# Edge rows and edge index built inside the node-logit stage, and another order of loads and index copies in the edge-logit loop

## What was changed

The work of `unit_rows` and of the first `rows_to_edges` moves into rounds of the `node_logits` pipeline (VectorE, TensorE, SyncE, GpSimd), and both stages go. The plan takes the last destination of each group straight from the input instead of from the padded copy, its steps on SyncE (store and reload of the tile list) stand some rounds apart, the indirect gathers of both lists stand at round boundaries, and the weights are loaded by ScalarE's queue. The matmul of the node logits has its operands swapped (8 x 128 out instead of 128 x 8), two tiles are copied at once into `aT`, and after the last tile 49 transposes bring the logits to nodes by partition; `as_d` is stored once, with row p x 49 + t for node t x 128 + p, instead of a tile at a time. In `gather_logits` SyncE loads the source parts (`lob`, `hib`) ahead of `dlb`, and the index lists `ix` of the gathers are copied by GpSimd one chunk ahead into four buffers, instead of by a DMA into two.

```diff
-                        def weights(n, j):
-                            if isinstance(n, int) and n * S + j == 0:
-                                for h in range(H):
...
                             if step == 1:
+                                sp.dma_start(hi[:, 0:E // GE], a["dst"][0:E // GE * GE].rearrange("(g e) -> e g", e=GE)[GE - 1:GE]).then_inc(hi_in, 16)
+                            elif step == 4:
                                 for flat, name in zip(tables, ("src", "dst")):
                                     sp.dma_start(flat[0:E], a[name]).then_inc(edges_in, 16)
-                            elif step == 2:
+                            elif step == 5:
                                 sp.wait_ge(pad_set, 2)
                                 for k, flat in enumerate(tables):
                                     sp.dma_start(flat[E:NG * GE].rearrange("(a e) -> a e", a=1), padv[:, k]).then_inc(edges_in, 16)
-                            elif step == 3:
-                                sp.wait_ge(edges_in, 64)
-                                sp.dma_start(hi, dst_d[:, GE - 1:GE].rearrange("g e -> e g")).then_inc(hi_in, 16)
-                            elif step == 2 * S - 1:
-                                sp.wait_ge(gidx, 1)
-                                sp.dma_start(tile_d.rearrange("(c p) -> p c", p=CP), ti).then_inc(tile_out, 16)
-                                sp.wait_ge(tile_out, 16)
-                                sp.dma_start(trow[0:1, 3:3 + U], tile_d.rearrange("(a u) -> a u", a=1)).then_inc(tile_in, 16)
-                                sp.dma_start(trow0[:], tile_d.rearrange("(a u) -> a u", a=1)).then_inc(tile_in, 16)
-                        pipeline(sp, S, NT, [(0, load), (0, weights), (0, plan)])
...
+                        def store_tiles():
+                            sp.wait_ge(gidx, 1)
+                            sp.dma_start(tile_d.rearrange("(c p) -> p c", p=CP), ti).then_inc(tile_out, 16)
+
+                        def load_tiles():
+                            sp.wait_ge(tile_out, 16)
+                            sp.dma_start(trow[0:1, 3:3 + U], tile_d.rearrange("(a u) -> a u", a=1)).then_inc(tile_in, 16)
+                            sp.dma_start(trow0[:], tile_d.rearrange("(a u) -> a u", a=1)).then_inc(tile_in, 16)
+
+                        def store_source_rows():
+                            sp.wait_ge(rows_b, 2)
+                            sp.dma_start(lob_d.rearrange("(q p) e -> p q e", p=CP), loRb).then_inc(rows_out, 16)
+                            sp.dma_start(hib_d.rearrange("(q p) e -> p q e", p=CP), hiRb).then_inc(rows_out, 16)
+
+                        def store_destination_rows():
+                            sp.wait_ge(rows_b, 3)
+                            sp.dma_start(dlb_d.rearrange("(q p) e -> p q e", p=CP), dlRb).then_inc(rows_out, 16)
+                        pipeline(sp, S, NT, [(0, load), (0, plan)],
+                                 [(4, (), store_tiles), (5, (), load_tiles), (7, (), store_source_rows), (9, (), store_destination_rows)])
+                        sp.wait_ge(for_store, 1)
+                        sp.dma_start(as_d.rearrange("(p t) e -> p (t e)", p=P), aS).then_inc(stored, 16)
                         sp.wait_ge(tile_in, 32)
+                        sp.wait_ge(rows_out, 48)
+                        sp.wait_ge(stored, 16)
 
                     @block.vector
...
+                            if step_of(n, j) in (1, 2):
                                 dve.wait_ge(w_in, 16 * H)
                                 dve.wait_ge(att_in, 32)
-                                for s in range(2):
...
                                 dve.wait_ge(hi_in, 16)
...
+                            elif step == 7:
...
+                        def source_rows():
+                            dve.wait_ge(rows_in, 16 * NC)
+                            nc.vector.tensor_scalar(loR, srcRi, P - 1, None, ALU.bitwise_and).then_inc(lo_steps, 1)
+                            dve.wait_ge(lo_steps, 1)
+                            nc.vector.tensor_copy(loRb, loR).then_inc(rows_b, 1)
+                            dve.wait_ge(rows_b, 1)
+                            nc.vector.tensor_scalar(loR, srcRi, 7, None, ALU.arith_shift_right).then_inc(lo_steps, 1)
+                            dve.wait_ge(lo_steps, 2)
+                            nc.vector.tensor_copy(hiRb, loR).then_inc(rows_b, 1)
+
+                        def source_index():
+                            dve.wait_ge(rows_b, 2)
+                            nc.vector.tensor_scalar(srcR, loRb, float(NT), None, ALU.mult).then_inc(index_ready, 1)
+                            dve.wait_ge(index_ready, 1)
+                            nc.vector.tensor_tensor(srcR, srcR, hiRb, ALU.add).then_inc(index_ready, 1)
+                            dve.wait_ge(dst_rows_in, 16 * NC)
+                            nc.vector.tensor_copy(dstR[:], dstRi).then_inc(rows_f, 1)
+
+                        def destination_rows():
+                            dve.wait_ge(keys, 8 + NC)
+                            dve.wait_ge(rows_f, 1)
+                            for q in range(NC):
+                                nc.vector.tensor_scalar(dlR[:, q], dstR[:, q], tbase[:, q:q + 1], None, ALU.subtract).then_inc(rows_f, 1)
+                            dve.wait_ge(rows_f, 1 + NC)
+                            nc.vector.tensor_copy(dlRb, dlR[:]).then_inc(rows_b, 1)
+
+                        def groups():
+                            dve.wait_ge(unit_iota, 1)
...
+                            nc.vector.tensor_scalar_add(tilef, uidxf, 1.0).then_inc(group_steps, 1)
...
+                        def edge_index():
+                            for k in range(2):
+                                dve.wait_ge(turned, k + 1)
+                                nc.vector.tensor_copy(srcE[:].rearrange("p (u k) -> p k u", k=2)[:, k], pt[:, k, 0:U]).then_inc(copied, 1)
+                        pipeline(dve, S, NT, [(0, stats), (1, normalise), (0, fold), (0, plan)],
+                                 [(5, (), source_rows), (6, (), source_index), (7, (), destination_rows), (8, (), edge_index), (9, (), groups)])
+                        dve.wait_ge(logits_turned, 1)
+                        nc.vector.tensor_copy(aS.rearrange("p (t e) -> p t e", e=H), psB[:, 0:NT * 2 * H].rearrange("p (t e) -> p t e", e=2 * H)[:, :, 0:H]).then_inc(for_store, 1)
+                        dve.wait_ge(group_steps, 7)
+                        dve.wait_ge(copied, 2)
 
...
+                            nc.gpsimd.memset(hi[:, E // GE:NG], NP - 1).then_inc(hi_end, 1)
                         nc.gpsimd.memset(padv[:, 0], 0).then_inc(pad_set, 1)
...
-                            if step == 5:
...
                                 nc.gpsimd.partition_broadcast(key, key1, P).then_inc(key_b, 1)
-                            elif step in (2 * S - 1, NT - 1):
-                                pool.wait_ge(gidx, 2)
-                                rows, table = (dstRi, dst_d) if step == NT - 1 else (srcRi, src_d)
-                                for q in range(NC):
-                                    pool.indirect_dma_start(rows[:, q], None, table, bass.IndirectOffsetOnAxis(ap=gc[:, q:q + 1], axis=0)
-                                                            ).then_inc(rows_in, 16)
-                        pipeline(pool, S, NT, [(0, deviation), (0, plan)])
-                        pool.wait_ge(rows_in, 32 * NC)
+
+                        def source_rows():
+                            pool.wait_ge(edges_in, 64)
+                            pool.wait_ge(gidx, 2)
+                            for q in range(NC):
+                                pool.indirect_dma_start(srcRi[:, q], None, src_d, bass.IndirectOffsetOnAxis(ap=gc[:, q:q + 1], axis=0)
+                                                        ).then_inc(rows_in, 16)
+
+                        def destination_rows():
+                            for q in range(NC):
+                                pool.indirect_dma_start(dstRi[:, q], None, dst_d, bass.IndirectOffsetOnAxis(ap=gc[:, q:q + 1], axis=0)
+                                                        ).then_inc(dst_rows_in, 16)
+                        pipeline(pool, S, NT, [(0, deviation), (0, plan)], [(3, (), source_rows), (4, (), destination_rows)])
...
+                            if j % 2 == 0:
+                                reused(pe, kept[j // 2], n, n)
                             for k in range(KD):
-                                last = nc.tensor.matmul(psA[:, j % 2, 0:2 * H], xT[:, j, k * P:(k + 1) * P], wa[:, k], start=(k == 0), stop=(k == KD - 1))
+                                last = nc.tensor.matmul(psA[:, j // 2, (j % 2) * P:(j % 2 + 1) * P], wa[:, k], xT[:, j, k * P:(k + 1) * P],
+                                                        start=(k == 0), stop=(k == KD - 1))
...
+                        def turn_index():
+                            pe.wait_ge(index_ready, 2)
```

(130 more changed lines are left out.)

8 lines of the change are left out of this document (2 added, 6 removed).

## The computation

```python
def _layernorm(x, axis=-1, eps=1e-05):
    m = jnp.mean(x, axis=axis, keepdims=True)
    v = jnp.var(x, axis=axis, keepdims=True)
    return (x - m) / jnp.sqrt(v + eps)

edge_index = jnp.stack([src, dst])            # dst is sorted
# inside the graph layer, x is layernorm(x), 4 heads of 128
xp = jnp.einsum('ni,hio->hno', x, Wh)
a_src = jnp.einsum('hno,ho->hn', xp, att_src)
a_dst = jnp.einsum('hno,ho->hn', xp, att_dst)
e = a_src[:, src] + a_dst[:, dst]
e = jnp.where(e > 0, e, NEG_SLOPE * e)
alpha = jax.vmap(lambda l: _segment_softmax(l, dst, N))(e)
out_h = jax.vmap(lambda a, m: jax.ops.segment_sum(a[:, None] * m, dst, num_segments=N))(alpha, xp[:, src])
# then the output projection, the residual and the routed feed-forward layer
```

## The kernel as it stood

| what | value |
|---|---|
| time, median of 3 runs | 2895.94 us (2895.91 to 2902.8) |
| the profiled execution: its time / its span | 2888.48 us / 2886.8 us |
| mean granted TensorE clock | 0.955 |
| busy PE / DVE / ACT / POOL, share of the span | 85% / 65% / 45% / 56% |
| window 80 to 100 us: PE, DVE, ACT, POOL busy of 20 us; DMA share | 20.00, 13.20, 6.11, 6.68; 0.85 |
| window 180 to 200 us: PE, DVE, ACT, POOL busy of 20 us; DMA share | 1.78, 8.58, 0.00, 0.77; 0.22 |
| window 460 to 500 us: PE, DVE, ACT, POOL busy of 40 us; DMA share | 32.87, 28.25, 27.11, 25.10; 0.71 |
| window 540 to 580 us, in which the edge-logit loop ends: ACT busy of 40 us | 16.66 |
| indirect gathers of the edge-logit loop (L541) | 232, mean 956 ns, some 0.30 us of issue between them |
| first matmul of the edge-logit loop | at 205.42 us |

### Profiler output for the unedited kernel

The page is one execution under the profiler, slowest core; times in us unless marked ns, Lnnn a source line. Parts: engine busy times, 40 slices in busy tenths (PEclk is TensorE's granted clock), DMA queues, the critical chain, the costliest instruction groups (busy, mean ns, idle before and its releaser), DMA issues. The chain is left out here.

```text
span 2886.8 us, 64672 instructions
## 1 busy us (share of the span) xinstructions
PE 2440.1 (85%) x16588; PEld 1975.0 (68%) x16589; DVE 1886.0 (65%) x4502; ACT 1311.5 (45%) x3101; POOL 1617.2 (56%) x1670
## 2 busy tenths in 40 slices
PE   3957887779888888888888888869999984999998
PEld 3947777734478888888888888835555543777776
DVE  4646767793498778777777777748777764333332
ACT  1326666501355555555555555524444432444444
POOL 2325666521167777777777777711343435666665
PEclk9999999989989999999999999979999997999999
DMA  4846667547367777777777777744455523976775
GB/s 128 223 123 202 214 202 220 165 103 159 112 185 203 202 205 203 204 200 203 201 200 202 203 202 202 203 129 149 123 148 131 145 75 99 220 153 114 128 133 99
DMA packets 312509, 484.59 MB, mean 168 GB/s; under 512 B 147807, under 2 KB 162191, under 8 KB 312386
## 3 DMA queue, kind: packets, MB, share of 16 engines
q0 software_dynamic: 107280, 287.55, 39.3%
q1 hardware_dynamic: 174784, 156.08, 20.4%
q10 hardware_dynamic: 30342, 39.70, 3.9%
HBM read 404.31 MB, written 83.31 MB: 169 GB/s over the span
## 5 line engine op out<-in xcount | busy, mean ns | idle before, releaser
L910 POOL DMA_INDIRECT g<-xp_d,ix x832 | 826.4, 993 | 263.9 <-issue 208.3
L1009 PE MATMUL psO<-g,wh 128*128 x5568 | 715.4, 279 | 0.0
L1009 PEld LDWEIGHTS psO<-g,wh 128*128 128x128 f32 x5568 | 679.6, 196 | 0.0
L1005 PE MATMUL psO<-first,onehot 128*128 128x137 f32 x1856 | 322.2, 297 | 158.8 <-ACT first L984 156.6
L984 ACT ACTIVATE first<-g,first 128x128 f32 x928 | 319.1, 391 | 280.6 <-SPq L891 274.1
L980 ACT ACTIVATE wh<-onehot,first 128x128 f32<-128x128 f32 x928 | 316.7, 388 | 217.3 <-DVE onehot L941 114.7
L1005 PEld LDWEIGHTS psO<-first,onehot 128*128 128x128 f32 x1856 | 256.6, 196 | 194.5 <-ACT first L984 185.8
L944 DVE TENSOR_TENSOR wh<-onehot,first 128x512 f32<-128x512 f32 x464 | 321.5, 693 | 48.2
L606 PE MATMUL psV<-t,loT 128*128 128x196 bf16 x2088 | 264.2, 259 | 82.5 <-DVE acc L578 64.4
L961 DVE TENSOR_TENSOR acc<-acc,psO 128x265 f32 x464 | 197.3, 425 | 171.0 <-PE psO L1009 156.1
L541 POOL DMA_INDIRECT gs<-as_d,ixC x232 | 221.7, 956 | 150.0 <-DMA ixC<-srcE 88.6
(11 more groups left out here) (272 smaller groups left out, 3634.8 us busy)
## 6 DMA issues: line engine op xcount, KB each, us to landing
x10E<-dlb_d SPq DMA_DIRECT2D x58, 512.0 KB
lob<-lob_d SPq DMA_DIRECT2D x58, 384.0 KB
hib<-hib_d SPq DMA_DIRECT2D x58, 384.0 KB
g<-xp_d,ix POOLq DMA_INDIRECT x832, 3.7
xT_d<-xT ACTq DMA_DIRECT2D x49, 256.0 KB, 4.9
x10E<-xT_d POOLq DMA_DIRECT2D x49, 256.0 KB
xp_d<-x10E ACTq DMA_DIRECT2D x49, 256.0 KB
xpF<-xp_d SPq DMA_DIRECT2D x49, 256.0 KB
```

The costliest lines, as they stand in the source:

```text
L910: pool.indirect_dma_start(g[:, s, k].rearrange("p h o -> p (h o)"), None, xp_d, bass.IndirectOffsetOnAxis(ap=ix[:, s, k:k + 1], axis=0)).t ...
L1005: nc.tensor.matmul(psO[:, s % 4, 0, 0:HD + 9], onehot[:, w, k], first[:, w, k], start=(k == 0), stop=(k == UT - 1))
L1009: last = nc.tensor.matmul(psO[:, s % 4, bank, at:at + HD], wh[:, w, k, h - 1], g[:, bass.ds(slot_of, 1), k, h].rearrange("p a o -> p (a o) ...
```

## A guess before measuring

The prediction bounded the loop by GpSimd's gathers plus list copy and the node stage by TensorE and DMA near their limit. Savings of 15 + 3 + 11 + 29 = 58 us gave 2838 us, range 2808 to 2866 us.

## On the chip

The edit saved 2.9% of the run time.

| | before | changed |
|---|---|---|
| time, median | 2896.79 us (4 runs) | 2810.30 us (2806.43 to 2811.89, 4 runs) |
| ratio | | 0.9711, 95% interval 0.969 to 0.9732 |
| profiled execution: time / span | 2888.48 / 2886.8 us | 2810.09 / 2808.4 us |
| busy PE / DVE / ACT / POOL | 85 / 65 / 45 / 56% | 85 / 68 / 47 / 58% |

A forecast was written before the change was run, and what follows sets the result against it.

The forecast's parts named there:

- the stream of node tiles: Node-logit stage: spreading the plan's waits returns about 15 us, weights on another queue and no early edge-table wait perhaps 3.
- the stretch up to the loop: From the node stage's last copy to the next stage's start: 27 us falls to about 16, returning 11 us.
- I take 5.7 us a chunk: 58 x 0.5 = 29 us less.: Loop of edge logits: 6.2 us a chunk falls to 5.7 over 58 chunks, 29 us less.
- its own floor, 5.4 us: Loop of edge logits, lists copied by GpSimd: four gathers of 1.25 us plus the copy, 5.4 us a chunk.
- Both queue behind SyncE's wait for older gathers: Loop of edge logits: GpSimd's 81.0 us wait for index lists and VectorE's 90.5 us for parts follow SyncE's wait.
- Spreading these waits over rounds should return about 15 us: Node-logit stage: SyncE's plan waits, which stop x loads, are spread over rounds; about 15 us returned.
- 3 more at the start: Node-logit stage: weights on another queue and no early wait for the edge tables return perhaps 3 us.
- Swapping the sum's operands [...] moves little: Node-logit matmul: still 128 columns to load or stream, TensorE and DMA near their limit at 2.45 us a tile.
- The way to slower: Streamed columns not overlapping weight loads cost 39 us, gathers' landing still paces the loop; about 2906 us, chance of slower 0.03.

## Looking back

### Why the forecast named the right direction, and where its terms failed

The main cause of the gain (2896.79 to 2810.30 us, 86.5 us less) is that SyncE no longer waits, inside the loop of edge logits, for gathers two chunks old before it issues the next loads. Put alone into the old kernel, the new loop took 2840.82 us against 2896.69, 55.9 us less; with the index lists alone given back to SyncE's DMA, with two buffers and that wait, the changed kernel took 2860.35 us against 2810.30, 50 us more. The stretch between the node stage and the loop gave another 19.4 us in the traces, and the stream of node tiles at most 6 us.

- Forecast: 2838 us, in 2808 to 2866. Measured: 2810.30 us, at the fast edge. The direction was right; the three terms, 18 us for the stream of node tiles, 11 us for the stretch up to the loop and 29 us for the loop, measured 1.9, 19.4 and 63.6 us in the traces. Two terms were too small by 43 us together and one too large by 16 us, so it is in part luck that the sum stayed in the range.
- "I take 5.7 us a chunk: 58 x 0.5 = 29 us less." This is the loop of edge logits, and the term was mis-sized, at less than half. The loop went from 360.6 us to 297.0, from 6.2 to 5.1 us a chunk, though the wait that the forecast named was the right one. The forecast padded its own floor, 5.4 us, because ScalarE takes a gather's result nearly 5 us after GpSimd has finished and only two result buffers exist. But with two buffers GpSimd has a whole chunk of its own, 5.08 us, between the end of a gather and the moment when it needs that buffer again: the landing fits in. In the changed kernel GpSimd waited for ScalarE's copy of the result 2.7 us in all. The floor was high too: the list's copy, 0.19 us, fits largely into a gap that stood between the gathers anyway, so a cycle is 5.08 us and not 5.4.
- "Both queue behind SyncE's wait for older gathers", said of VectorE's wait for the source parts and GpSimd's for its index lists. Right, and it is most of the loop's story. In the run with the lists loaded by DMA into two buffers and the wait put back the loop took 344.9 us, 47.9 of the 63.6 us that it had gained; SyncE issued nothing from 301.35 to 305.43 us, VectorE waited 58.3 us for the parts and GpSimd 64.1 us for its lists. Lists still loaded by DMA, but into four buffers and behind a wait for gathers four chunks old, gave 2812.04 us, so neither the DMA of the list nor its place behind 1.28 MB of rows was the cost. Putting the destination rows first again gave 2809.41 us, so once the lists are copied the order does not matter either. The last 15.7 us of the loop came with the new order and a looser wait for the destination rows; no run takes them apart while SyncE's wait stands.
- "Spreading these waits over rounds should return about 15 us", and 3 more at the start: this is the plan's work beside the stream of node tiles. This step failed: 1.9 us came, at most 6 by another trace with the old stage (last input at 165.29 us). It looked at the waits that the change takes out of the stream of x loads and not at what it puts in. The stores of the edge rows now stand between x loads; VectorE waited for x 8.26 us behind the first two and 2.88 us behind the third. With these three stores moved behind the last x load the kernel took 2798.46 us, 11.8 less, and the last input came at 147.7 us instead of 159.35. That makes 13.6 us of the 18. A first wait of VectorE for x, 8.01 us before the change, is still 6.08 us, and 4.75 us with the stores moved; no run takes it apart. GpSimd's part of the plan was not spread at all: it pauses 6.19 us ahead of its partition broadcast and 7.13 us behind it, nearly as before (6.76 and 7.57).
- "Swapping the sum's operands [...] moves little", the operands of the node-logit matmul. Right in time, wrong in its reason. TensorE's tile fell from 2.45 to 1.55 us where it runs freely, so it was not near a limit that the swap keeps; with the operands put back the kernel took 2806.60 us and the last input came within 1 us, because the pauses for x loads came at the same places. TensorE was then busy 20.00 of 20 us from 120 us on, so the swap may pay once the row stores are moved; that pair was not tried.
- The stretch from the last copy of node logits to the first load of the loop, in which two stages went: forecast 27 us to 16, measured 26.9 to 8.2. The 49 transposes were costed at 0.22 us each, the pitch of full 128-column loads in the old stage; they took 4.07 us, 0.083 us each, and store and barrier 3.4 us instead of 5.
- The way to slower, 128 streamed columns that do not overlap with the weight loads and cost 0.8 us a tile more: not seen. Eight such matmuls took 1.04 us (up to 1.88 us after a long pause), against 1.72 us with the old operands.

### What to carry to other kernels

A wait in the queue that issues loads is paid by every load behind it. Before you price a load by its own landing, ask which semaphore its issue waits for, and how recent the work behind it is; two more small buffers for the index lists, with the later wait that they allow, were worth 48 us here (2860.35 against 2812.04 us). When work moves into a running stream, its stores share the stream's queue: price them there, and put them behind the stream's last load if their readers come later (12 us here).

### What the runs showed of the hardware

**Transfers of 116 and 106 rows go with a low DMA share and a late landing.** In the changed kernel, while all engines of the core wait for x behind the row stores (116 partitions), and while the last x tile (106 rows) loads, the windows read:

```profile
106.00:107.00 1.00, 0.00 (x0) 0.00 (x0) 0.00 (x0) 0.00 (x0) 0.00 (x0) 0.50 0.25 91
107.00:108.00 1.00, 0.00 (x0) 0.00 (x0) 0.00 (x0) 0.00 (x0) 0.00 (x0) 0.50 0.21 80
...
155.00:156.00 1.00, 0.00 (x0) 0.00 (x0) 0.00 (x0) 0.00 (x0) 0.00 (x0) 1.00 0.14 53
156.00:157.00 1.00, 0.00 (x0) 0.00 (x0) 0.00 (x0) 0.00 (x0) 0.00 (x0) 0.63 0.13 49
157.00:158.00 1.00, 0.00 (x0) 0.00 (x0) 0.00 (x0) 0.00 (x0) 0.00 (x0) 0.50 0.14 53
```
The share is a mean over the 16 DMA engines: 0.25 is what four engines give when they are always busy, 0.13 what two give; the windows do not name engines. The last tile's load is issued at 151.30 us and used at 159.35, and the same wait, 7.6 to 9.5 us, of VectorE ends the stream in every trace, also in that of the kernel before. The Trainium skill, "DMA: Bandwidth & Descriptors", section "Why a DMA increments its semaphore by 16 and not by 1", says that a DMA runs on the largest number of engines up to 16 that divides the outer dimension of its access patterns; that is 4 for 116 rows and 2 for 106, and these shares of 0.21 to 0.25 and 0.13 to 0.14 agree. Its section "Queues, rings and completion order" says that each DMA engine takes a queue's descriptors in order, which fits x loads held up on a few engines behind row stores; the run with the stores moved, 11.8 us faster, agrees, but engine by engine no run here shows it. Stores or a last load of a shape that divides by 16 were not tried.

**TensorE's rate in the stage with the old operands is not explained by the granted clock.** Before the change and in the run with the operands put back, four transposes take 1.09 us nearly throughout the stage though the granted clock reads 1.00, also where TensorE is busy 20.00 of 20 us (80 to 160 us before, 120 to 160 us with the operands back). In the changed kernel the same four take 0.66 us at 1.00, and 1.12 us again after the long pauses at 110 and 130 us, where windows read a granted clock of 0.50 to 0.62 (1.00 is 2.4 GHz, 0.50 is 1.2 GHz). Which of the two levels TensorE had in the old stage stays open; what differs beside these transposes is the logit matmuls, which load 128 columns and stream 8, or load 8 and stream 128, and the copies behind them.
